# Final weighted sums of a routed feed-forward layer, moved from GpSimd to ScalarE and TensorE; result rows stored contiguously per partition

## The edit

The numbers of the pairs are changed so that the 8 rows of results that belong to one partition and one group lie behind each other in DRAM (4 KB), where there was 1 KB for each token tile. The POOL part of the final sums is taken out. Every group of four token tiles is now divided: DVE keeps the first two or three, and the last one or two (`FIN_ACT`, 12 tiles of the 32) are done as follows: PE puts `h_all` into a PSUM bank by a product with the identity, ACT scales both result rows of each tile by their weights, PE adds them to the bank by identity products, and ACT copies the bank back to `h_all`. ACT also issues the stores; it copies and stores a group after it has scaled the next one.

```diff
-POOL_GROUPS = (2, 5)
+FIN_ACT = (1, 2, 1, 2, 1, 2, 1, 2)
+FIN_BANK = (4, 5, 2, 3, 0, 1, 6, 7)
...
-            res = results.rearrange("(t p k) c -> p t k c", k=TOPK, p=P)
+            res = results.rearrange("(p t k) c -> p t k c", k=TOPK, p=P)
...
-            pool.iota(number[:, :], pattern=[[TOPK * P, NT]], base=0, channel_multiplier=TOPK,
+            pool.iota(number[:, :], pattern=[[TOPK, NT]], base=0, channel_multiplier=TOPK * NT,
...
-            for g in POOL_GROUPS:
-                pool.wait_ge(sem(f"fin_in{g}"), 16)
-                hg = h_all[:, g * FG:(g + 1) * FG, :]
-                for k in range(TOPK):
-                    w = w12[:, k, g * FG:(g + 1) * FG].rearrange("p (t a) -> p t a", a=1).to_broadcast([P, FG, C])
-                    pool.tensor_tensor(y_fin[:, g, :, k, :], y_fin[:, g, :, k, :], w, ALU.mult)\
...
-                    pool.tensor_tensor(hg, hg, y_fin[:, g, :, k, :], ALU.add).then_inc(sem("fin_made_pool"), 1)
...
+            pe.wait_ge(sem("y_made"), NTILE)
+            def fin_sum(g, part, first, last):
+                n = FIN_ACT[g]
+                return pe.matmul(bank[FIN_BANK[g]][:, 0:n * C].rearrange("p (t c) -> p t c", c=C), ident[:, :], part,
+                                 start=first, stop=last)
+            for g in range(NFG):
+                fin_sum(g, h_all[:, (g + 1) * FG - FIN_ACT[g]:(g + 1) * FG, :], True, False)
+            for g in range(NFG):
+                pe.wait_ge(sem("fin_scaled"), g + 1)
+                for k in range(TOPK):
+                    last = fin_sum(g, y_fin[:, g, FG - FIN_ACT[g]:, k, :], False, k == TOPK - 1)
+                last.then_inc(sem("fin_summed"), 1)
...
-                if g in POOL_GROUPS:
-                    act.wait_ge(sem("fin_made_pool"), 2 * TOPK * (POOL_GROUPS.index(g) + 1))
-                else:
-                    act.wait_ge(sem("fin_made"), TOPK * (g + 1 - sum(q < g for q in POOL_GROUPS)))
-                act.dma_start(o[:, g * FG:(g + 1) * FG, :], h_all[:, g * FG:(g + 1) * FG, :]).then_inc(sem("out_written"), 16)
+            act.wait_ge(sem("weights_made"), 1)
+            for s in range(NFG + 1):
+                g = s
+                if g < NFG:
+                    act.wait_ge(sem(f"fin_in{g}"), 16)
+                    for t in range(FG - FIN_ACT[g], FG):
+                        for k in range(TOPK):
+                            last = act.activation(y_fin[:, g, t, k, :], y_fin[:, g, t, k, :], ACT.Copy,
+                                                  scale=w12[:, k, g * FG + t:g * FG + t + 1])
+                    last.then_inc(sem("fin_scaled"), 1)
+                g = s - 1
+                if g >= 0:
+                    n = FIN_ACT[g]
+                    act.wait_ge(sem("fin_summed"), g + 1)
+                    act.activation(h_all[:, (g + 1) * FG - n:(g + 1) * FG, :].rearrange("p t c -> p (t c)"),
+                                   bank[FIN_BANK[g]][:, 0:n * C], ACT.Copy).then_inc(sem("fin_kept"), 1)
+                    act.wait_ge(sem("fin_kept"), g + 1)
+                    act.wait_ge(sem("fin_made"), TOPK * (g + 1))
+                    act.dma_start(o[:, g * FG:(g + 1) * FG, :], h_all[:, g * FG:(g + 1) * FG, :]).then_inc(sem("out_written"), 16)
...
-            for n, g in enumerate(g for g in range(NFG) if g not in POOL_GROUPS):
+            for g in range(NFG):
                 dve.wait_ge(sem(f"fin_in{g}"), 16)
                 for k in range(TOPK):
-                    for t in range(g * FG, (g + 1) * FG):
+                    for t in range(g * FG, (g + 1) * FG - FIN_ACT[g]):
```

More of the change, by code:

```diff
@@ L425, in _ @@
             steps(pool, 0, 4, 11, XR, NTILE - 1, collect)
-            pool.wait_ge(sem("weights_made"), 1)
-            done = 0
-            for g in POOL_GROUPS:
-                pool.wait_ge(sem(f"fin_in{g}"), 16)
-                hg = h_all[:, g * FG:(g + 1) * FG, :]
-                for k in range(TOPK):
-                    w = w12[:, k, g * FG:(g + 1) * FG].rearrange("p (t a) -> p t a", a=1).to_broadcast([P, FG, C])
-                    pool.tensor_tensor(y_fin[:, g, :, k, :], y_fin[:, g, :, k, :], w, ALU.mult)\
-                        .then_inc(sem("fin_made_pool"), 1)
-                    pool.wait_ge(sem("fin_made_pool"), done + 1)
-                    pool.tensor_tensor(hg, hg, y_fin[:, g, :, k, :], ALU.add).then_inc(sem("fin_made_pool"), 1)
-                    done += 2
-                    if k < TOPK - 1:
-                        pool.wait_ge(sem("fin_made_pool"), done)
         @block.tensor
@@ L842, in _ @@
             o = out.rearrange("b (t p) c -> p (b t) c", p=P)
-            for g in range(NFG):
-                if g in POOL_GROUPS:
-                    act.wait_ge(sem("fin_made_pool"), 2 * TOPK * (POOL_GROUPS.index(g) + 1))
-                else:
-                    act.wait_ge(sem("fin_made"), TOPK * (g + 1 - sum(q < g for q in POOL_GROUPS)))
-                act.dma_start(o[:, g * FG:(g + 1) * FG, :], h_all[:, g * FG:(g + 1) * FG, :]).then_inc(sem("out_written"), 16)
+            act.wait_ge(sem("weights_made"), 1)
[17 more added lines that the diff above has]
+                    act.dma_start(o[:, g * FG:(g + 1) * FG, :], h_all[:, g * FG:(g + 1) * FG, :]).then_inc(sem("out_written"), 16)
             act.wait_ge(sem("out_written"), 16 * NFG)
@@ L1231, in _ @@
                     if k < TOPK - 1:
-                        dve.wait_ge(sem("fin_made"), TOPK * n + k + 1)
+                        dve.wait_ge(sem("fin_made"), TOPK * g + k + 1)
 _INS = ['x', 'L0_tok_emb_2', 'L0_tok_emb_3', 'L0_tok_emb_4', 'L0_tok_proj_w', 'L0_tok_proj_b', 'L0_attn_Wqkv',
```

## What the kernel has to compute

```python
def _L0_ffn_ref(hidden_states, Wgate, bgate, Wg, bg, Wu, bu, Wd, bd):
    x = hidden_states.reshape(-1, Hs)
    probs = jax.nn.softmax(x @ Wgate + bgate, axis=-1)
    router_w, sel = jax.lax.top_k(probs, K)              # K = 2
    comb = (jax.nn.one_hot(sel, E, dtype=x.dtype) * router_w[..., None]).sum(axis=1)
    ...
        h = jax.nn.silu(x @ Wg_e + bg_e) * (x @ Wu_e + bu_e)
        acc = acc + w_e[:, None] * (h @ Wd_e + bd_e)     # over the 32 experts
...
h = h + _L0_attn_ref(_layernorm(h, axis=-1), ...)
h = h + _L0_ffn_ref(_layernorm(h, axis=-1), ...)
```

## Baseline

| | |
|---|---|
| time, median of 3 runs | 490.08 us (489.34 to 490.23) |
| span of the profiled execution | 489.5 us |
| last scatter into `results` issued by POOL | 459.57 us |
| eight loads of `results` issued by SP | from 461.83 us |
| first final sum on DVE | 465.87 us |
| busy share of the span, PE / DVE / ACT / POOL | 73% / 62% / 49% / 59% |
| loads of `results`: size, median from issue to landing | 8 of 512 KB, 7.5 us |
| stores of the output: size, median from issue to landing | 8 of 256 KB, 2.6 us |

### One profiled run, no edit

How to read it: one execution, slowest core, us unless ns; L and a number is a source line. 1 busy time by engine, 2 the same in 40 slices (tenths; PEclk the granted TensorE clock), 3 DMA queues, 4 the chain that set the end, 5 groups by cost and what they waited for, 6 DMA issues and landing times. The chain is left out here.

```text
span 489.5 us, 12195 instructions
## 1 busy us (share of the span) xinstructions
PE 355.7 (73%) x2936; PEld 293.4 (60%) x2937; DVE 301.5 (62%) x1312; ACT 238.6 (49%) x581; POOL 287.2 (59%) x354
## 2 busy tenths in 40 slices
PE   1126455554557989999998835999999999999300
PEld 1125454454554546666665512999999999999200
DVE  7622323232333588999998561777777777777297
ACT  0121121212122289888897323677777777777100
POOL 1777767776750012687888774366666566666461
PEclk9996755566688799999999556899999999999755
DMA  2153535354549000011111111233222222210194
GB/s 54 47 173 113 170 114 176 113 166 120 155 133 242 2 1 2 23 47 41 35 39 45 52 50 50 71 95 93 82 79 81 77 81 83 65 41 12 40 359 117
DMA packets 52968, 43.27 MB, mean 88 GB/s; under 512 B 7606, under 2 KB 49346, under 8 KB 52942
## 3 DMA queue, kind: packets, MB, share of 16 engines
q1 hardware_dynamic: 40558, 26.03, 19.1%
q0 software_dynamic: 8160, 14.84, 9.4%
q10 hardware_dynamic: 4224, 2.10, 1.5%
HBM read 30.15 MB, written 14.81 MB: 92 GB/s over the span
## 5 line engine op out<-in xcount | busy, mean ns | idle before, releaser
L421 POOL DMA_INDIRECT results<-row_mem,pair_i x95 | 93.3, 982 | 67.3 <-issue 51.8
L376 POOL DMA_INDIRECT grams_mem<-in_L_tok_emb,id_ring x96 | 92.4, 963 | 38.2 <-issue 24.4
L676 PE MATMUL bank<-row_mem,att_mem 128*128 128x128 f32 x760 | 101.9, 278 | 0.0
L676 PEld LDWEIGHTS bank<-row_mem,att_mem 128*128 128x128 f32 x760 | 93.9, 194 | 0.1
L1195 DVE SCALAR_TENSOR_TENSOR gramsT_mem<-bank,att_mem,gramsT_mem 128x128 f32<-128x128 f32 x190 | 57.9, 346 | 41.9 <-ACT gramsT_mem L827 38.5
L827 ACT ACTIVATE gramsT_mem<-bank,att_mem 128x128 f32<-128x128 f32 x190 | 59.3, 363 | 49.3 <-PE bank L676 49.3
L412 POOL DMA_INDIRECT regions<-row_mem,slot x64 | 63.0, 985 | 18.9 <-issue 15.2
L486 PE MATMUL bank<-ident,grams_mem 128*128 128x128 f32 x96 | 23.8, 419 | 61.9 <-DMA grams_mem<-in_L_tok_emb,id_ring 61.9
L690 PE MATMUL bank<-wd,gramsT_mem 128*128 x380 | 63.3, 289 | 0.0
L835 ACT ACTIVATE att_mem<-wgu_mem 128x516 f32 x95 | 60.0, 631 | 0.5 <-issue 0.4
L486 PEld LDWEIGHTS bank<-ident,grams_mem 128*128 128x128 f32 x96 | 17.8, 216 | 65.5 <-DMA grams_mem<-in_L_tok_emb,id_ring 42.0
(11 more groups left out here) (241 smaller groups left out, 633.3 us busy)
## 6 DMA issues: line engine op xcount, KB each, us to landing
grams_mem<-regions SPq DMA_DIRECT2D x95, 66.0 KB, 1.8
wgu_mem<-in_L_ffn_Wg SPq DMA_DIRECT2D x16, 256.0 KB
wgu_mem<-in_L_ffn_Wu SPq DMA_DIRECT2D x16, 256.0 KB
wd<-in_L_ffn_Wd SPq DMA_DIRECT2D x16, 256.0 KB
wgu_mem<-results SPq DMA_DIRECT2D x8, 512.0 KB, 7.5
regions<-pad_row SPq DMA_DIRECT2D x1, 2112.0 KB, 11.6
out_h<-h_all ACTq DMA_DIRECT2D x8, 256.0 KB, 2.6
grams_mem<-in_L_tok_emb,id_ring POOLq DMA_INDIRECT x96, 2.6
```

Of the source, the lines that this page charges most:

```text
L376: pool.indirect_dma_start(grams[:, u, t, n, :], None, emb[n], bass.IndirectOffsetOnAxis(ap=id_ring[:, u, k:k + 1], axis=0))\
L421: pool.indirect_dma_start(results, bass.IndirectOffsetOnAxis(ap=pair_i[:, u, :], axis=0), yy[:, u % YR, :], None, bounds_check=NPAIR - 1, ...
L676: last = pe.matmul(bank[u % 2][:, c * P:(c + 1) * P], wr[:, u % WR, c * P:(c + 1) * P], xgT[:, u % 2, :], start=True, stop=True)
```

## Expected

ACT and PE's rounds were taken to bound the end: first two-tile group stored by 470.9 us, three more at 4.35 each to about 484.0, landing 2.3, span end near 486.3; predicted 486.6 us, range 483.5 to 489.2.

## Measured

Run time went down by 0.72%.

The changed kernel took 487.35 us (median of 15 runs, 484.52 to 489.53), the kernel before 491.06 us (median of 15, 488.77 to 493.21). The ratio is 0.9928 with a 95% interval of 0.9905 to 0.9950: 0.7% faster, or about 3.5 us (0.0072 x 491.06), with an interval of 2.5 to 4.7 us.

A forecast was written before the change was run, and what follows sets the result against it.

The forecast's parts named there:

- That DVE and POOL hold each other up, at a cost of about 7.5 us for one group: Final sums: eight DVE sums took 9.66 us with POOL working, 2.20 alone; the two delaying each other costs about 7.5 us.
- That nothing moves before the first load: Before the final sums: nothing changes until the last scatter has landed, so the first sum begins near 465.9 us as before.
- That DVE would be done near 478.4: Final sums: without POOL, DVE's 40 sums take 11 us, about 12.5 with waits, ending near 478.4 against 486.8.
- That ACT, with PE at half clock, would set the end instead of DVE, and give back over half of what DVE gains: Final sums and stores: ACT and PE hold the last store to about 484.0 us; gain about 3.2 us, not 8.
- the steady cost of two groups: ACT's round for a two-tile group: scaling 1.24 us, sum with hand-off 2.2, copy and store issue 0.9, together 4.35.
- The one term that was off: PE's final sums: granted clock 0.50, so the products of a pair of tiles take about 2.1 us.
- The way to end slower: Final stage: non-overlapping ACT-PE-ACT hand-offs cost 0.7 us more in each of eight steps, or loads slow; about 492, chance 0.08.

## Review

### Why the prediction came out right

**The main cause of the measured outcome** is that POOL no longer runs tensor operations beside DVE's final sums. With POOL's two groups given to DVE and nothing else changed, the kernel was 0.62% faster than before (about 3.0 us; interval 0.36% to 0.89%), and the whole change 0.72%. With eight POOL operations on data that nobody reads added to the changed kernel, ten DVE sums took 9.46 us instead of 2.82, and the tail, the time from the issue of the first load of `results` to the end of the span, went from 22.5 back to the 27.7 us of the kernel before; up to 1.9 us of that last step came from a lower TensorE clock in that one execution.

**That DVE and POOL hold each other up, at a cost of about 7.5 us for one group**, was read from one row of eight sums that took 9.66 us instead of 2.20. For DVE it held; that POOL was held up too is not shown. In the kernel before, the eight POOL operations ran from 469.0 to 478.8 us, and DVE did eight sums in that time, one for one. A sum took 1.19 us beside a POOL operation of 1.04 and 1.42 us beside one of 1.26, so each ended 0.15 us after the operation that it went with. The Trainium skill, page "SBUF — State Buffer", section "Who interferes with whom", says that a DVE instruction with two SBUF inputs contends with a GpSimd instruction that reads SBUF. Of DVE's two-port modes and GpSimd the same section says that whichever issues first has the shared pair of ports for its whole instruction, and the other is blocked for as long. These sums read both inputs from SBUF, and the traces agree with sums that end only behind POOL's operation; which came first can't be told, as most of the pairs start within 0.01 us of each other. No run here moves an operand, so the ports as the reason are the page's statement and not shown. The section also says that a DVE instruction with at most one SBUF input, outside those modes, does not contend, which no run here shows.

**That nothing moves before the first load** held within 0.2 us (461.83 and 462.01), and the first sum came 0.2 us sooner, 465.67, by the larger pieces.

**That DVE would be done near 478.4** was close: 477.3.

**That ACT, with PE at half clock, would set the end instead of DVE, and give back over half of what DVE gains**, was the step that kept the forecast from being 8 us. It held: the steady cost of two groups was forecast as 4.35 us and measured as 4.28 (copies of the second and the fourth group at 470.38 and 474.66 us). With PE kept busy so that the clock stayed at 1.00, the tail was 2.0 us shorter (20.5) and ACT no longer waited for the sum of a two-tile group, except for the last, when it has nothing else left to do.

**The one term that was off** in the profiled execution is that the clock would stay at 0.50 to the end. It rose just before 476 us, the sums of the last two of the four two-tile groups (those of whose four token tiles ACT and PE sum two) took about 1.1 us instead of 2.1, and the last store was issued by 482.1 us instead of the forecast 484.0. So that profile gained 5.2 us in the tail, where 3.2 had been forecast.

**Over many runs the gain was 3.5 us, not 5.2**, with an interval of 2.5 to 4.7. The forecast was 486.6 us, from 490.08 for the kernel before; measured were 487.35 and 491.06. A late rise of the clock costs 0.9 us for each two-tile group, and it came at about 476 us in the changed kernel's profile, about 480.7 with the old numbering of rows, and not at all in the execution beside a busy POOL. If most of the changed kernel's executions see it late, their gain is 3.3 to 4.3 us, which fits the ratio. When the clock rose in the other executions is not recorded, but the mean granted clock of each is. Four of the 15 executions of the changed kernel, the profiled one among them, had a mean of 0.868 to 0.871 and spans of 482.7 to 484.5 us; the other eleven had 0.854 to 0.861 and 485.1 to 487.7 us. In the kernel in which DVE does all the sums and PE has no part in them, the ten spans don't follow the clock (0.849 to 0.862). That supports the reading, by which the assumed low clock was right or nearly so for most executions and wrong for the profiled one; but a mean over the whole span doesn't say in which stretch the clock was lower, and this part stays open.

**The way to end slower** (hand-offs that don't overlap, or 4 KB pieces that load more slowly) did not come true: the hand-offs were about as costly as assumed, and the larger pieces loaded faster. With the new numbering alone the kernel was the same as before within the interval (ratio 0.9958 to 1.0012), its tail 0.4 us shorter. Sharing sums with ACT and PE over taking POOL out gave 2.2 us in the profiles (24.7 against 22.5), while the intervals of the two ratios overlap.

### What to carry to other kernels

When one DVE instruction of a row of equal ones takes four times its usual time and the trace shows no wait, look at what POOL does in that stretch; work given to POOL to relieve DVE can cost DVE more than it takes off, here 7.5 us lost for 16 sums that DVE does in 4.4. When sums are then moved to another engine, follow its whole round of scaling, product, copy and store at the clock that PE will have there: that round, not DVE, set the end, and keeping PE's clock up took another 2 us off the tail. Compare stretches that begin at a common event (here the first load's issue) where the effect is smaller than what the earlier part varies by.

### What the runs showed of the hardware

- Beside POOL's tensor operations of 512 columns, DVE got one sum of 128 columns done per operation: eight sums took 9.66 us beside eight operations, each ending 0.15 us after one of them. It made no great difference whether both worked on the same tensors: with POOL on unrelated data, ten sums, eight of them beside POOL, took 9.46 us. ACT's scalings kept their time beside POOL, 1.28 us for four.
- The granted clock can rise from 0.50 to 1.00 in the middle of a stretch in which PE is busy only in part: in the changed kernel just before 476 us after 10 us at 0.50, in which PE was busy 60 to 87% of each 2 us. In almost the same schedule with the old numbering it rose 4.8 us later, and beside a busy POOL, where PE was idle for longer, not before the end.
- Eight loads of 512 KB in pieces of 4 KB instead of 1 KB: the eight issues took 3.8 us instead of 7.3, and the transfers of a stretch of 2 us, stores included, reached 426 GB/s where they had run at 347 to 380.
